# Graph recommender scores: both hops carried inside the following pass over the edges

### What is the reference?

```python
all_emb = concatenate([user_emb, item_emb])          # 37,500 nodes x 64
acc = e = all_emb
for _ in range(3):                                   # 375,000 edges (rows, cols, vals)
    e = segment_sum(vals[:, None] * e[cols], rows, num_segments=N_NODES)
    acc = acc + e
light_out = acc / 4
gamma_id = sum(light_out[:N_USERS][users] * light_out[N_USERS:][items], axis=1)
gamma_lm = sum((0.1 * (phi3 @ phi4) @ ulm_t + 0.9 * phi2 @ ulm_t)[users] * item_lm[items], axis=1)
y = 0.5 * gamma_id + gamma_lm
```

### What was edited?

The hop of level n is no longer carried behind its picks but within the pass of level n+1. In a pass that carries, each body of 16 units takes one pair of sets, one set in every 8 units: TensorE spreads a set's columns behind unit 1 and sums it behind unit 4, VectorE compares ahead of unit 3, ScalarE takes the sums and stages the set after next ahead of unit 7. GpSimd runs `add_in_pass` beside it. The first hop always has 2 pairs (16 columns, in two bodies taken out of the loop), the second always 6 (48 columns, the whole pass). Columns beyond 16 or 48 are carried one by one behind the picks of that level (for the second hop, behind the closing up of the third level's list), at least one, which can be an empty one. Both sets now share one PSUM bank for columns and sums, passed on by `s_hop_bank`. The list of the first hop and that of the second change places, the bit mask is loaded at the end of a pass (behind the last use of buffer 3) instead of at chunk 3, and the zeros tile is half as wide, so that there are twice as many zeroing DMAs of half the size.

```diff
+    PAIRS = (2, BODIES + 1)
+    IN_PASS = [pairs * 2 * SET for pairs in PAIRS]
...
# SyncE
                     for chunk in range(CHUNKS):
-                        broadcast(chunk)
-                        if chunk == BUFFERS - 1:
-                            sp.dma_start(bit_mask, bits_dram).then_inc(s_reloaded, 16)
-                        if level < LAST and chunk % 2 and chunk // 2 < len(zeroings):
-                            at, n = zeroings[chunk // 2]
+                        broadcast(level, chunk)
+                        if level < LAST and chunk < len(zeroings):
+                            at, n = zeroings[chunk]
                             sp.dma_start(by_partition(weights[level])[:, at:at + n], zeros[:, 0:n]).then_inc(s_zeroed[level], 16)
+                    take(sp, s_low_used[TAIL], 1)
+                    sp.dma_start(bit_mask, bits_dram).then_inc(s_reloaded, 16)
...
# GpSimd
-            def add_level(level):
+            def add_in_pass(level):
                 for h in range(2):
                     take(pool, s_idx[h], 1)
                     for j in range(SET):
                         gather(h, j, level)
                 here(0, level)
-                more = pool.value_load(rounds_i[0:1, level, 2:3], min_val=1, max_val=W // (2 * SET) - 1)
-                with pool.Fori(0, more) as r:
+                with pool.Fori(0, PAIRS[level] - 1) as r:
                     for h in range(2):
                         add_sums(h, level)
                 add_sums(0, level, more_come=False)
                 add_sums(1, level, more_come=False, next_comes=False)
+
+            def add_beyond(level):
+                columns = pool.value_load(rounds_i[0:1, level, 1:2], min_val=1, max_val=W - IN_PASS[level])
+                with pool.Fori(0, columns) as k:
+                    take(pool, s_idx[0], 1)
+                    gather(0, 0, level)
+                    here(0, level, 1)
+                    add_sums(0, level, more_come=False, next_comes=False, n=1)
...
+                    if level:
+                        add_beyond(level - 1)
                     take(pool, s_zeroed[level], 16 * len(zeroings))
-                    add_level(level)
-                    pool.sem_inc(s_hop_done, 1)
+                    add_in_pass(level)
 
                 take(pool, s_pass["pool"], 1)
+                add_beyond(LAST - 1)
...
# ScalarE, in make_steps
+            def carry_set(hop, i):
+                h, level, pair, next_pair = i // 8, *hop
+                take_sums(h)
+                if next_pair:
+                    stage(level, (pair + 1) * (2 * SET) + h * SET, h)
...
                 for u in range(UNITS):
                     i = h * UNITS + u
+                    if hop is not None and i % 8 == 7:
+                        carry_set(hop, i)
...
# TensorE, in read_body
                     if i % 2:
-                        own_words(i // 2, i == n - 1)
+                        own_words(level, i // 2, i == n - 1)
+                    if carries and i % 8 == 1:
+                        spread_cols(i // 8)
+                    if carries and i % 8 == 4:
+                        sum_cols(i // 8)
+                if carries and n < BODY:
+                    sum_cols(1)
...
# VectorE, in read_body
                 for i in range(n):
+                    if carries and i % 8 == 3:
+                        carry(level - 1, i // 8)
...
-                    for name in s_list:
-                        dve.sem_inc(s_list[name], 1)
-                    carry_level(level)
-                    take(dve, s_hop_done, 1)
+                    dve.sem_inc(s_hop_bank, 1)
+                    if level:
+                        dve.sem_inc(s_list["pe"], 1)
+                        beyond(level - 1)
+                    dve.sem_inc(s_list["act"], 1)
```

More of the change, by code:

```diff
@@ L74, in rec_kernel @@
     LEAST_ROUNDS = (2, 2, MAIN + 1, 2)
+    PAIRS = (2, BODIES + 1)
+    IN_PASS = [pairs * 2 * SET for pairs in PAIRS]
+    assert BODY == 16 and TAIL == 3 and BUFFERS == TAIL + 1
     SLOTS, PER_SLOT, LAG = 4, 2, 2
@@ L121, in rec_kernel @@
         field = lambda n: lists[:, n * W:(n + 1) * W]
-        list_r = [field(0), field(3), *(field(8)[:, a:b] for a, b in HALVES)]
-        list_c = [field(1), field(4), *(field(6)[:, a:b] for a, b in HALVES)]
-        list_v = [field(2), field(5), *(field(7)[:, a:b] for a, b in HALVES)]
+        list_r = [field(3), field(0), *(field(8)[:, a:b] for a, b in HALVES)]
+        list_c = [field(4), field(1), *(field(6)[:, a:b] for a, b in HALVES)]
+        list_v = [field(5), field(2), *(field(7)[:, a:b] for a, b in HALVES)]
         most_rounds = [r.shape[1] // (2 * SET) for r in list_r]
@@ L143, in rec_kernel @@
         records = lists[:, 6 * W:9 * W].rearrange("p (w f) -> p w f", f=3)
[L144 to L147, removed]
+        word_of, masked = [], []
+        for level in range(LEVELS):
+            beside_list = carver(lists[:, 3 * W:6 * W] if level == LAST else lists[:, 0:3 * W])
+            word_of.append(beside_list([P, BUFFERS, UNITS * HALF_SETS * RUN], u8))
+            masked.append(beside_list([P, 4, HALF_SETS * RUN]))
+        bit_mask = field(8).bitcast(i32)
+        assert 4 * 2 * W == TAIL * UNITS * RUNS * RUN
         distance = [field(3).bitcast(i16)[:, n * W:(n + 1) * W] for n in range(2)]
         hit = field(4).bitcast(i16)[:, 0:W]
+        counted = field(1).bitcast(i16)[:, 0:W]
         word = sb("word", [P, W], i32)
@@ L362, in rec_kernel @@
         s_diag = [sem(f"s_diag{h}") for h in range(2)]
-        s_cols = [sem(f"s_cols{h}") for h in range(2)]
+        s_cols = sem("s_cols")
         s_sel = [sem(f"s_sel{h}") for h in range(2)]
@@ L499, in add_sums @@
                 take(pool, s_sums[h], 1)
-                for j in range(SET):
+                for j in range(n):
                     pool.indirect_dma_start(weights[level], bass.IndirectOffsetOnAxis(dst[:, h, j:j + 1], 0), sums[:, h, j, :], None,
@@ L619, in _, with stage, take_sums, first_pair @@
             act.dma_start(bits_dram, temp).then_inc(s_bits, 16)
-            def stage(level, at, h):
-                spot = bass.ds(at, SET)
-                act.activation(rcv4[:, h, :, :], list_rcv[level][:, :, spot], ACT.Copy).then_inc(s_staged[h], 1)
+            def stage(level, at, h, n=SET):
+                spot = bass.ds(at, n)
+                act.activation(rcv4[:, h, :, 0:n], list_rcv[level][:, :, spot], ACT.Copy).then_inc(s_staged[h], 1)
                 take(act, s_staged[h], 1)
-                act.activation(rc_i[:, h, :, :], rcv4[:, h, 0:2, :], ACT.Copy).then_inc(s_idx[h], 1)
-                for j in range(SET):
+                act.activation(rc_i[:, h, :, 0:n], rcv4[:, h, 0:2, 0:n], ACT.Copy).then_inc(s_idx[h], 1)
+                for j in range(n):
                     last = act.activation(diag[:, h, j, :], ident[:, :], ACT.Copy, scale=c4[:, h, j:j + 1])
                 last.then_inc(s_diag[h], 1)
-            def take_sums(h):
+            def take_sums(h, n=SET):
                 take(act, s_summed[h], 1)
                 take(act, s_sums_used[h], 1)
-                act.activation(sums[:, h, :, :].rearrange("p j d -> p (j d)"), sums_bank[h][:, 0:SET * GROUP], ACT.Copy).then_inc(s_sums[h], 1)
-            def carry(level):
+                act.activation(sums[:, h, 0:n, :].rearrange("p j d -> p (j d)"), sums_bank[:, 0:n * GROUP], ACT.Copy).then_inc(s_read, 1)
+                take(act, s_read, 1)
+                act.sem_inc(s_sums[h], 1)
+                act.sem_inc(s_hop_bank, 1)
+            def first_pair(level):
                 take(act, s_list["act"], 1)
@@ L641, in carry, with beyond @@
                     stage(level, h * SET, h)
[L642 to L648, removed]
+            def beyond(level):
+                columns = act.value_load(rounds_i[0:1, level, 1:2], min_val=1, max_val=W - IN_PASS[level])
+                with act.Fori(0, columns) as k:
+                    stage(level, k + IN_PASS[level], 0, 1)
+                    take_sums(0, 1)
             def last_stage(level, at, g):
@@ L667, in tell, with make_steps @@
                 act.sem_inc(s_low_here[h], 1)
-            def make_steps(h, more=True):
+            def carry_set(hop, i):
[3 more added lines that the diff above has]
+                    stage(level, (pair + 1) * (2 * SET) + h * SET, h)
+            def make_steps(h, more=True, hop=None):
                 if more:
@@ L720, in _ @@
                     tell(0)
-                    with act.Fori(0, BODIES) as k:
+                    alone = PAIRS[0] if level == 1 else 0
+                    for k in range(alone):
                         for h in range(BUFFERS):
-                            make_steps(h)
+                            make_steps(h, hop=(0, k, k < alone - 1))
+                    with act.Fori(alone, BODIES) as k:
+                        for h in range(BUFFERS):
+                            make_steps(h, hop=(1, k, True) if level == LAST else None)
```

(95 more changed lines are left out.)

49 lines of the change are left out of this document (26 added, 23 removed).

### Where does the old version spend its time?

How to read it: one execution, slowest core, us unless ns; L and a number is a source line. 1 busy time by engine, 2 the same in 40 slices (tenths; PEclk the granted TensorE clock), 3 DMA queues, 4 the chain that set the end, 5 groups by cost and what they waited for, 6 DMA issues and landing times. The chain is left out here.

```text
span 2260.4 us, 21586 instructions; the slowest of 8 cores (1911.3 to 2260.4 us)
## 1 busy us (share of the span) xinstructions
PE 564.1 (25%) x6598; PEld 228.2 (10%) x6598; DVE 885.4 (39%) x1386; ACT 581.2 (26%) x813; POOL 953.5 (42%) x928
## 2 busy tenths in 40 slices
PE   0256623046621323206650010001101111110111
PEld 0111102001100211101110000000000000000000
DVE  6368883058888211107998501982000000000000
ACT  3167811067810100007870011111111111111111
POOL 1000035300036577720000466886666656666654
PEclk9977865567765555556995555555555555555555
DMA  7499901299900111139961011001111111111111
GB/s 251 117 275 266 242 1 12 44 267 273 263 1 1 17 20 20 20 57 235 230 155 56 15 22 19 16 19 22 21 22 23 24 20 22 23 22 21 24 20 17
DMA packets 66682, 180.68 MB, mean 80 GB/s; under 512 B 32269, under 2 KB 32525, under 8 KB 53837
## 3 DMA queue, kind: packets, MB, share of 16 engines
q1 hardware_dynamic: 30557, 149.47, 25.6%
q0 software_dynamic: 35936, 29.12, 8.1%
q10 hardware_dynamic: 144, 1.57, 0.2%
HBM read 150.03 MB, written 30.05 MB: 80 GB/s over the span
## 5 line engine op out<-in xcount | busy, mean ns | idle before, releaser
L537 POOL DMA_INDIRECT work<-emb,last_idx x320 | 323.5, 1011 | 513.2 <-POOLq L389 427.5
L679 ACT ACTIVATE work<-lists,step_bias 128x2048 f16<-128x2048 uint8 x207 | 399.2, 1992 | 252.3 <-ACTq L389 252.3
L1055 DVE SCALAR_TENSOR_TENSOR lists<-lists,digits,map_bank 128x1024 f32<-128x1024 uint8 x276 | 344.2, 1277 | 112.6 <-DVEq L389 112.2
L539 POOL DMA_INDIRECT work<-weights,last_idx x320 | 325.0, 1016 | 86.4 <-issue 81.0
L820 PE MATMUL bank<-work 128*64 128x64 f32 x640 | 105.5, 321 | 946.2 <-issue 583.5
L660 ACT ACTIVATE work<-work,last_cvr 128x64 f32<-128x64 f32 x320 | 93.9, 340 | 823.8 <-ACTq L389 552.8
L527 POOL DMA_INDIRECT found<-edge_records,at_i x72 | 81.0, 1125 | 458.5 <-POOLq L389 434.2
L1360 DVE TENSOR_TENSOR light<-light,bank 64x256 f32<-64x256 f32 x1 | 0.4, 414 | 618.9 <-DVEq L389 618.9
L788 PE MATMUL map_bank<-work,step_map 64*32 64x512 f16 x3312 | 164.7, 472 | 225.3 <-PEq L389 222.3
L820 PEld LDWEIGHTS bank<-work 128*64 128x64 f32 x640 | 80.3, 216 | 972.0 <-issue 972.0
L501 POOL DMA_INDIRECT weights<-work,dst x64 | 102.7, 1605 | 93.9 <-POOLq L389 47.3
(11 more groups left out here) (259 smaller groups left out, 820.9 us busy)
## 6 DMA issues: line engine op xcount, KB each, us to landing
lists<-row_low_digits SPq DMA_DIRECT2D x138, 512.0 KB, 13.0
lists<-row_words SPq DMA_DIRECT2D x276, 128.0 KB, 10.0
weights<-zeros SPq DMA_DIRECT2D x18, 1024.0 KB, 14.1
work<-emb,last_idx POOLq DMA_INDIRECT x320
work<-weights,last_idx POOLq DMA_INDIRECT x320
edge_records<-lists SPq DMA_DIRECT2D x1, 4608.0 KB, 19.4
lists<-row_bits SPq DMA_DIRECT2D x3, 1536.0 KB, 25.0
lists<-vals SPq DMA_DIRECT2D x2, 1536.0 KB, 17.4
```

The source lines that it names most:

```text
L537: pool.indirect_dma_start(last_source[:, t, j, :], None, emb, bass.IndirectOffsetOnAxis(last_col(t, j), 0)).then_inc(s_last_got[t], 16)
L539: pool.indirect_dma_start(last_weight[:, t, j, :], None, weights[1], bass.IndirectOffsetOnAxis(last_row(t, j), 0)).then_inc(s_last_got[t], 16)
L679: act.activation(steps[:, b, :, :].rearrange("p r c -> p (r c)"), low[:, h, u * RUNS * RUN:(u + 1) * RUNS * RUN], ACT.Sign, bias=step_bias ...
L1055: dve.scalar_tensor_tensor(masked[:, i % 4, :], word_of[:, h, u * HALF_SETS * RUN:(u + 1) * HALF_SETS * RUN], digits[:, 0:1], map_banks[:, ...
```

### What were the times without the change?

| | us |
|---|---|
| median of 3 runs (lowest to highest) | 2262.43 (2247.85 to 2266.46) |
| the profiled execution | 2262.16 |
| its span, on core 7, the slowest | 2260.4 |
| spans of the eight cores | 1911.3 to 2260.4 |
| core 7: first, second, third pass | 97 to 299, 440 to 640, 1003 to 1188 |
| core 7: first hop and next bitmap | 349 to 440 |
| core 7: second hop and next bitmap | 741 to 1003 |
| core 7: closing up the first part of the last list | 1188 to 1268 |
| core 7: last levels | 1268 to 2250 |

### What did the forecast say?

The prediction took GpSimd to set the third pass once the hops left the serial path: 329 - 120 - 25 - 10 = 174 us less, giving 2088 us, between 2030 and 2180 in 8 cases of 10.

### What happened to the run time?

| | before | after |
|---|---|---|
| median of 10 runs each (lowest to highest), us | 2247.56 (2240.01 to 2274.99) | 2098.38 (2086.61 to 2155.76) |
| the profiled execution's span, us | 2260.4 | 2085.2 |

A forecast was written before the change was run, and what follows sets the result against it.

The forecast's parts named there:

- 329 had been said: Both hops leave the serial path: of 91 and 262 us about 12 each stay, so about 329 us go.
- The third pass is set by GpSimd: Third pass: GpSimd needs 20 us per set, 12 sets at least 240 us; about 305 in place of 185, +120.
- VectorE gets 39 us more beside its 148, which fits: Third pass: VectorE's 39 us of added hop work was said to fit beside its 148 us busy.
- The cost of landing: Third pass: GpSimd's adds land among the broadcasts, on engines 91% busy; 1 us more per column, 48 us.
- the 305 us: Third pass: forecast length with GpSimd setting the pace, in place of 185 us.
- The second pass, with four sets: Second pass: carries four sets in its first two bodies, about +25 us.
- the columns beyond and the later bit mask: Columns beyond those carried in the passes and the later bit mask load: about 10 us cost together.
- The rival: Adds landing among broadcasts: a column takes 11 us instead of 5, about 2360 us; slower by over 1% given 0.08.

### Why the prediction came out right, and where it missed

The direction and the main gain were right. The measured cause of the gain is that the two hops no longer stand by themselves between a pass and the next: the stretch from the marks to the next pass fell from 90.5 to 4.6 us and from 262.3 to 9.5 us (core 7), 338.7 us, where 329 had been said. More than half of it was given back inside the passes that carry the hops: +33.6 us in the second and +154.7 in the third. That leaves about 148 us, as the medians do (2247.56 to 2098.38 us). 2088 us had been forecast, 10 below. Part of that closeness is luck. The forecast gain was 174 us, 25 more than the measured 149, and it was taken from a median of 3 executions, 2262 us, 15 above the median of 10. Of the terms, 10 us more were saved on the hops than said, the third pass gave back 35 more and the second 9 more, and the columns beyond cost 7 less.

**"The third pass is set by GpSimd" was the step that failed.** The third pass carries the second hop's twelve sets of four columns. It was said that GpSimd needs 20 us a set undisturbed and about 1 us more per column among the broadcasts, and that the pass would take 305 us. It took 340 on core 7 and 329 on cores 0 to 3. GpSimd did not set it: with the indirect adds left out of both passes, the third pass of cores 0 to 3 took 332.6 us in place of 328.7. What set it is the hop's work on the in-order engines, in line with the pass's own. A set has TensorE spread the columns (2.1 us), VectorE compare and scale (3.4), TensorE sum (4.2), and ScalarE copy the sums and stage the set after next (2.4) before it makes the steps that TensorE needs next (2.0). The units run only two ahead between these engines, so that each stands while another works for the hop. 25.8 us of comparisons added on VectorE made the pass 25 us longer; 22.8 us of TensorE work removed made it 24 us shorter. ScalarE's part of the chain was read from the trace and not changed by itself in a run.

**"VectorE gets 39 us more beside its 148, which fits" failed with it.** The sum of busy time did fit (185 us in 340). But busy time that fits does not say that it overlaps: an engine in order pays for an insertion wherever its partner waits for the next piece.

**The cost of landing was too small.** About 1 us more per column had been estimated. Where GpSimd does limit, in the kernel with the set handled earlier and most of the sums left out, a set took 26.5 us against 20 before, 1.6 us more per column. Adds that follow each other within a set were 4.4 us apart in the hop before the change; in two sets of core 7's third pass that follow each other they were 5.4, 6.6 and 8.8 us apart, and 4.4, 7.9 and 7.6. The Trainium skill, "DMA: Bandwidth & Descriptors", section "Anatomy of one DMA — SWDGE (gpsimd) path", says that the fixed cost of such a transfer is mostly the wait for completion, above all when it writes to HBM; the trace agrees in so far as the add's instruction stayed at 1.6 us, while the idle time ahead of the adds that the profile puts down to the landing of an add grew from 14.9 to 70.9 us. (The rest of GpSimd's idle time there, 61.2 us at the first adds of the sets, holds its waits for sums.) So GpSimd's limit is about 310 us, what the third pass took in that kernel with VectorE waiting for GpSimd, right below the measured pass, and the 305 us came near the truth for a reason that was not the one at work.

**The forecast's other terms.** The second pass, with four sets, grew by 34 us where 25 had been said; the columns beyond and the later bit mask cost 3 us behind the third pass where 10 had been allowed for both. The rival, 11 us per column and 2360 us in all, did not come: a whole set took 26.6 us, not 44, and the landings were hidden behind the chain.

**The chain is not only where ScalarE stands.** From the trace I took the place where ScalarE waits for the sums, ahead of each eighth unit of the pass, for the largest part. With each set spread, compared and summed two units earlier the pass fell by 13.5 us only: that stop of ScalarE shrank by 53 us, but ScalarE waited 35 us more ahead of its steps and VectorE 23 us more for the spread columns.

**Left open.** Part of the chain's length is TensorE's clock. In the third pass the mean granted clock fell from 0.81 to 0.62 of 2.4 GHz, so that more of it ran at 1.2 GHz; in one set a look-up group of 16 matmuls took 1.05 us right behind each of TensorE's two stops of 4 to 5 us, and 0.62 us once TensorE had gone on without a stop of over 1 us; 0.63 us is also what it took at the end of the third pass before. The Trainium skill, "TensorE: Matmul & The Clock Gate", Part 1, says that the throttled level is the default and that activity releases it; this set agrees. How much of the 155 us the lower level makes was not separated by a run.

### What carries over to other kernels?

Work hidden in a pipelined loop is free only on an engine that no other engine waits for during it. Before putting a second job into the streams of several in-order engines, walk one insertion through all of them and add up the stops; busy sums and the pace of the slowest engine alone are lower bounds. Such a move can still pay well: here 339 us of serial work became 188 us inside the passes that carry it.

### What was not expected of the hardware?

With GpSimd's indirect adds left out of the passes, it sends a set's eight gathers back to back instead of two behind each add. On cores 0 to 3 this changed nothing, but on cores 4 to 7 the third pass went from 339 to 392 us. Core 7's third pass without the adds, then VectorE's waits ahead of masking there (695 to 1020) and on core 2, where the same stop is partly listed under TensorE:

```profile
694.00:1093.00 399.00, 213.39 (x2048) 67.03 (x2048) 185.00 (x320) 152.33 (x141) 98.69 (x96) 0.59 0.47 103
```

```profile
DVE lists L1108 <- DVEq L397: 145.2, 36, 17.7
```

```profile
DVE lists L1108 <- DVEq L397: 58.9, 26, 9.8
DVE lists L1108 <- PE map_bank L825: 53.5, 7, 8.9
```

The transfer engines were 47% busy, less than core 2's 56%, so it is not their share that ran out. All six executions showed it (core 4 at 1960 to 1982 us, against 1920 to 1946 in 13 of the changed kernel's 14 executions). The trace says where the time goes: ahead of the first and the ninth unit of a body VectorE stands ten times on core 7, for 3.8 to 5.3 us, 48 of the 60 us that this core's pass grew, and not once on cores 0 to 3, apart from the start of the pass. One of these stops:

```profile
854.41 2.47 DVE L1108 SCALAR_TENSOR_TENSOR lists<-lists,digits,map_bank 128x1024 f32<-128x1024 uint8 x2 [5.24 <-DVEq L397]
```

It ends 1.5 us behind GpSimd's eighth gather (851.98 to 852.9). It is not a late broadcast: the last packet of the word digits that VectorE needed there had moved by 803.2. What it waited for the profile doesn't name, and why the cores of one die alone suffer from the burst was not tried.
